# First maxima of the second attention inside the last batch of the first, with the keys' stack over the low query parts

## What was changed

The two normalisations, the transposition and the products of `B0` stand at steps 1, 7 and 10 of `A2` (before: 11, 17, 20). The maxima of the first 15 tiles of `B0`, their split and their transposition stand at steps 25 to 39 of `A2`, the places where the loop `A1` has the maxima of the next batch (before: all of them behind the 40 steps of `A2` and ahead of its output product). `KS` lies over `QL`, the low parts of heads 0 to 7, and the expert weights `W1` over `QH` of heads 8 to 15, so a group of `KS` is loaded together with its group of `QS`. The wait of TensorE and ScalarE for the weights of the routed block stands at their first use in the last batch of the second attention (before: ahead of the second attention).

```diff
--- before.py
+++ after.py
@@ -278,7 +278,7 @@
 ROTATED = {"q": 0, "qr": 1, "k": 4, "kr": 5}
 PLAIN = {"q": 0, "k": 4}
 
-SECOND_NORM_STEP, SECOND_TURN_STEP, SECOND_OPERAND_STEP = 11, 17, 20
+SECOND_NORM_STEP, SECOND_TURN_STEP, SECOND_OPERAND_STEP = 1, 7, 10
 
 
 def nothing(n):
@@ -287,8 +287,10 @@
 
 def before_second(n):
 
+    m, is_second = max_of(n)
     return (["hT"] * (n == SECOND_TURN_STEP)
-            + [x for x, later in ROTATED.items() if n == SECOND_OPERAND_STEP + later])
+            + [x for x, later in ROTATED.items() if n == SECOND_OPERAND_STEP + later]
+            + [f"max{m}"] * (is_second and n < ST_TILES) + ["turn0"] * (n == ST_TILES - 3))
 
 
 def first_following(n):
@@ -449,16 +451,16 @@
             [("PS", [P, PS_RING, 512], F32)],
 
             [("under_hidden", [P, FULL_RING * 512], F32), ("XE", [P, EXPERTS, TILES, C], F32)])
-        QH, QL, QS, KS, W1, W2, _, W1H, _, G = shared(
+        QH, QL, QS, W1, KS, W2, _, W1H, _, G = shared(
 
             [("QH", [P, HEADS, T], F32R), ("QL", [P, HEADS, T], F32R)],
 
-            [("QS", [P, HEADS, T], BF16), ("KS", [P, HEADS, T], BF16),
-             ("W1", [P, EXPERTS, FFN], F32), ("W2", [P, EXPERTS * FT, C], F32)],
-
-            [("under_stacks", [P, HEADS * T], F32), ("W1H", [P, EXPERTS, FFN], F32R)],
-
-            [("under_stacks_too", [P, HEADS * T], F32), ("G", [P, B, CHOICES, TILES, C], F32)])
+            [("QS", [P, HEADS, T], BF16), ("W1", [P, EXPERTS, FFN], F32),
+             ("KS", [P, HEADS, T], BF16), ("W2", [P, EXPERTS * FT, C], F32)],
+
+            [("under_stacks", [P, HEADS * T // 2], F32), ("W1H", [P, EXPERTS, FFN], F32R)],
+
+            [("under_stacks_too", [P, HEADS * T // 2], F32), ("G", [P, B, CHOICES, TILES, C], F32)])
         VH, VL, VS, W1Lb, spots, iota, ids, over, number, inside, place, fits, base = shared(
 
             [("VH", [P, TILES, HEADS, P], F32R), ("VL", [P, TILES, HEADS, HD_A], F32R)],
@@ -630,7 +632,7 @@
                                                       [sem(f"bank{k}_free") for k in range(WORK_BANKS)]),
                                       attention_names, first_following, [*(f"v{k}" for k in LATE_BEFORE), "out",
                                                                          *(f"v{k}" for k in LATE_AFTER)],
-                                      before_second, FIRST_MAXIMA + ["v", "out"],
+                                      before_second, ["v", "out"],
                                       dict(scores=ST_TILES, probs=ST_TILES, low=ST_TILES, causal=2 * ST_TILES, pv=ST_TILES, y=HEADS, summed=HEADS,
                                            inverse=HEADS // 2 * TILES, rows=HEADS // 2 * TILES),
                                       dict(probs=ST_BANKS, low=FULL_RING, pv=P_RING, y=PV_BANKS, rows=2 * TILES), 3,
@@ -735,13 +737,12 @@
 
                 sp.wait_ge(A2.scores.sem, A2.scores.at(0, PAIR_TILES * (g + 1)))
                 stack_queries(B0, g)
+                stack_keys(B0, g)
+            for g in range(GROUPS):
 
                 rows = QS[STACK:SHIFT_ROW, GROUP * g:GROUP * g + GROUP, :].rearrange("p h (i c) -> p (h i) c", c=HALF)
                 sp.dma_start(rows, ksel[0:SHIFT_ROW - STACK, 0:1, :].to_broadcast(
                     [SHIFT_ROW - STACK, GROUP * T // HALF, HALF])).then_inc(last_rows, 16)
-            for g in range(GROUPS):
-                sp.wait_ge(A2.scores.sem, A2.scores.at(0, PAIR_TILES * (GROUPS + g + 1)))
-                stack_keys(B0, g)
             for h in range(HEADS):
 
                 k = h % GROUP
@@ -1378,13 +1379,19 @@
                         if name == "q":
                             B0.work.wait_copied(pe, 0, "hT")
                         product(B0, 0, name, w, hT[:, :])
-
-            def second_maxima():
-                first_maxima(B0, stacks, lambda m: stacked(B0, 0, groups_at(m)))
+                m, is_second = max_of(n)
+                if is_second and n < ST_TILES:
+                    stacked(B0, 0, groups_at(m))
+                    max_scores(B0, 0, f"max{m}", m, stacks)
+                if n == ST_TILES - 3:
+                    turn_max(B0, 0, "turn0", 1)
+
+            def values_of_second():
                 small_values(B0, 0, BWv)
+                B0.work.wait_copied(pe, 0, "turn0")
 
             pe.wait_ge(loaded_b, 16 * 5)
-            first_attention(A2, 0, None, second_operands, second_maxima, lambda: None)
+            first_attention(A2, 0, None, second_operands, values_of_second, lambda: None)
 
             pe.wait_ge(last_rows, 16 * (GROUPS + HEADS))
 
@@ -1393,11 +1400,12 @@
                     if n == ROUTE_TURN_STEPS[k]:
                         turn_rows(M0, k, k)
                 if n == LOGITS_STEP:
+
+                    pe.wait_ge(loaded_moe, 16 * 6)
                     logits(M0, range(B - 1))
                 if n == COUNT_STEP:
                     count(M0, ROUTED, 0)
 
-            pe.wait_ge(loaded_moe, 16 * 6)
             small_attention((B0, B1, B2), second_products, ROTATED, BWv, BWo, lambda: None, first_routing)
 
             for k in range(B - 1):
@@ -1639,6 +1647,9 @@
                 if n == EXP_STEP:
                     routing_exp(M0, ROUTED)
                 e = n - WEIGHT_STEP
+                if e == 0:
+
+                    act.wait_ge(loaded_moe, 16 * 6)
                 if 0 <= e < EXPERTS:
                     nc.scalar.activation(w1_low_part(e), W1[:, e, :], ACT.Copy).then_inc(w1_rounded, 1)
                 if 0 <= e - 2 < EXPERTS:
@@ -1652,8 +1663,6 @@
 
             act.wait_ge(loaded_b, 16 * 5)
             attention(A2, 0, HD_A ** -0.5, 1, before_second)
-            act.wait_ge(loaded_moe, 16 * 6)
-
             act.wait_ge(zeroed, 2)
             small_values(B0, 0)
             small((B0, B1, B2), True, first_routing)
@@ -2008,9 +2017,15 @@
                     for k in range(3):
                         if n == SECOND_OPERAND_STEP + 4 * w + 1 + k:
                             operand(B0, 0, b_step, w, k, False)
+                m, is_second = max_of(n)
+                if is_second and n < ST_TILES:
+                    row_maxima(B0, 0, f"max{m}", m)
+                if n == ST_TILES - 5:
+                    split_maxima(B0, 0, b_step, 0, "max")
+                if n == ST_TILES - 3:
+                    turned(B0, 0, "turn0", 0)
 
             attention(A2, 0, step, 1, before_second, None)
-            first_maxima(B0, b_step)
             A2.work.wait_ready(dve, 0, "out")
             v.tensor_tensor(batch(X, B - 1), batch(X, B - 1), tokens(A2, "out"), ALU.add
                             ).then_inc(free(A2, "out"), 1)
```

## The program it belongs to

```python
def _layernorm(x, axis=-1, eps=1e-05):
    m = jnp.mean(x, axis=axis, keepdims=True)
    v = jnp.var(x, axis=axis, keepdims=True)
    return (x - m) / jnp.sqrt(v + eps)
...
    def _L0_attn_ref(x, w_kv_down, w_kv_up, w_q, w_out):        # 16 heads of 64, x is 4 x 512 x 128
        ...
        latent_kv = x @ w_kv_down
        kv = latent_kv @ w_kv_up
        k, v = (kv[..., :HD], kv[..., HD:])
        ...
        q = (x @ w_q).reshape(Bx, Tx, N_HEAD, HEAD_SIZE)
        scale = HEAD_SIZE ** (-0.5)
        att = jnp.einsum('bqhd,bkhd->bhqk', q, k) * scale
        causal = jnp.tril(jnp.ones((Tx, Tx), dtype=bool))
        att = jnp.where(causal, att, -jnp.inf)
        att = jax.nn.softmax(att, axis=-1)
        y = jnp.einsum('bhqk,bkhd->bqhd', att, v)
        y = y.reshape(Bx, Tx, HD)
        return y @ w_out
    ...
        def block_forward(x, ln1_g, ln1_b, Wqkv, Wproj, ln2_g, ln2_b, Wgate, W1, b1, W2, b2):
            ...
            h = layernorm(x, ln1_g, ln1_b)
            qkv = (h @ Wqkv).reshape(Bb, Tt, H, 3 * hd)         # 16 heads of 8
            ...
            q, k = (rope(q), rope(k))
            scores = jnp.einsum('bqhd,bkhd->bhqk', q, k) / math.sqrt(hd)
            ...
            probs = jax.nn.softmax(scores, axis=-1)
            attn = jnp.einsum('bhqk,bkhd->bqhd', probs, v).reshape(Bb, Tt, d) @ Wproj
            x = x + attn
            ...                                                 # top-2 routing, 8 experts, scatter, gather
            return x + moe.reshape(Bb, Tt, d)
...
    x = L0_attn_x
    x = x + _L0_attn_ref(_layernorm(x, axis=-1), L0_attn_w_kv_down, L0_attn_w_kv_up, L0_attn_w_q, L0_attn_w_out)
    x = x + _L0_ffn_ref(_layernorm(x, axis=-1), ...)
    x = x + _L1_attn_ref(_layernorm(x, axis=-1), ...)           # 16 heads of 8
    x = x + _L1_ffn_ref(_layernorm(x, axis=-1), ...)
    return x
```

## The kernel as it stood

| | |
|---|---|
| median of three runs | 1156.86 us (1156.01 to 1164.57) |
| profiled execution | 1155.11 us, span 1153.3 us |
| TensorE matmul busy | 953.8 us (83%) |
| VectorE busy | 868.8 us (75%) |
| ScalarE busy | 581.5 us (50%) |
| GpSimd busy | 561.2 us (49%) |
| chain that ended last | TensorE 53%, VectorE 28%, issue 7%, GpSimd 4%, DMA 3%, ScalarE 3% |

### Its profile

One profiled execution on the slowest core, in us unless ns is written; L12 is line 12 of the kernel. 1 busy time (PEld: TensorE's weight loads), 2 busy tenths in 40 slices (PEclk: granted clock), 3 DMA queues, 4 the chain that ended last, 5 costly groups with the idle time before them and its releaser, 6 DMA issues.

```text
span 1153.3 us, 20027 instructions
## 1 busy us (share of the span) xinstructions
PE 953.8 (83%) x6292; PEld 638.8 (55%) x6324; DVE 868.8 (75%) x2224; ACT 581.5 (50%) x1034; POOL 561.2 (49%) x939
## 2 busy tenths in 40 slices
PE   5899999999999998867888887853981578788888
PEld 2477777777777776745454544422880335354435
DVE  2889987998699869996887989853114599887953
ACT  3367755775677564732454544541630145455551
POOL 2088738873787477841434343314606543443320
PEclk9999999999999998977998988955995599999999
DMA  5000000000000000263313131003312531313101
GB/s 149 1 1 1 1 1 1 0 0 0 1 0 0 0 20 1 58 124 124 79 41 89 31 99 58 10 10 29 73 46 58 134 79 42 99 32 90 42 1 37
DMA packets 60663, 47.99 MB, mean 42 GB/s; under 512 B 14332, under 2 KB 56992, under 8 KB 60576
## 3 DMA queue, kind: packets, MB, share of 16 engines
q1 hardware_dynamic: 57888, 42.40, 13.9%
q0 software_dynamic: 2688, 4.54, 2.5%
HBM read 33.70 MB, written 12.58 MB: 40 GB/s over the span
## 4 chain that ended last, share of the span: by engine, by line
PE 53%; DVE 28%; issue 7%; POOL 4%; DMA 3%; ACT 3%; SPq 2%; another core or an unknown queue 1%; DVEq 0%; ACTq 0%; POOLq 0%
PE work L947 9%; PE scores L985 7%; PE values L1007 7%; PE work L956 6%; DVE MX L1759 6%; PE values L1021 5%; PE scores L981 3%; PE work L1134 3%; DVE sums L1806 3%; PE values L1345 2%; PE scores L986 2%; DVE yT L1802 2%; DVE QS L1783 2%; DVE MX L1755 2%; DMA KS<-k_pieces 1%
## 5 line engine op out<-in xcount | busy, mean ns | idle before, releaser
L1501 ACT ACTIVATE PS<-scores 128x512 f32<-128x512 f32 x320 | 186.4, 599 | 175.0 <-PE scores L981 173.0
L840 POOL TENSOR_SCALAR_AFFINE_SELECT PS<-PS 128x256 f32<-128x256 f32 (+1 forms) x320 | 117.5, 375 | 246.3 <-ACT PS L1501 244.6
L832 POOL TENSOR_TENSOR PL<-full,PH 128x512 fp32r<-128x512 f32 x160 | 205.4, 1284 | 29.3 <-POOL full L820 28.8
L1759 DVE TENSOR_REDUCE MX<-work 128x1 f32<-128x512 f32 (+2 forms) x384 | 177.0, 505 | 43.4 <-PE work L958 42.8
L956 PE MATMUL work<-KS,QS 72*128 72x512 bf16 (+3 forms) x512 | 147.5, 331 | 38.0 <-DMA KS<-k_pieces 22.3
L1476 ACT ACTIVATE full<-scores 128x512 f32<-128x512 f32 x160 | 95.5, 597 | 108.2 <-PE scores L986 75.1
L981 PE MATMUL scores<-QS,KS 108*128 108x384 bf16 (+3 forms) x512 | 130.0, 317 | 21.1 <-ACT PS L1501 10.6
L1751 DVE CUSTOM_DVE_ANT_0 work<-work,causal 128x128 f32<-128x128 f32 (+3 forms) x256 | 120.1, 501 | 29.7 <-PE work L956 28.0
L820 POOL TENSOR_SCALAR_AFFINE_SELECT PH<-PH 128x256 fp32r<-128x256 f32 (+1 forms) x160 | 60.7, 380 | 140.9 <-ACT PH L1477 140.3
L1806 DVE RECIPROCAL sums<-sums 128x128 f32<-128x128 f32 x128 | 120.6, 943 | 0.0
L958 PE MATMUL work<-causal,identb 128*128 128x128 bf16 x512 | 104.8, 235 | 0.0
(11 more groups left out here) (213 smaller groups left out, 2054.1 us busy)
## 6 DMA issues: line engine op xcount, KB each, us to landing
QS<-q_pieces SPq DMA_DIRECT2D x96, 96.0 KB
KS<-k_pieces SPq DMA_DIRECT2D x96, 96.0 KB
k_pieces<-piece SPq DMA_DIRECT2D x40, 128.0 KB, 2.4
q_pieces<-piece SPq DMA_DIRECT2D x24, 128.0 KB, 2.4
W<-in_w SPq DMA_DIRECT2D x1, 2048.0 KB, 8.1
exp_out<-sums SPq DMA_DIRECT2D x8, 256.0 KB, 2.3
rows_home<-yT SPq DMA_DIRECT2D x4, 256.0 KB, 2.3
out<-X SPq DMA_DIRECT2D x4, 256.0 KB, 2.3
```

Of the source, the lines that this page charges most:

```text
L832: nc.gpsimd.tensor_tensor(PL[:, n % P_RING, :], full[:, n % FULL_RING, :], PH[:, n % P_RING, :].bitcast(F32), ALU.subtract).then_inc(s.low ...
L840: nc.gpsimd.affine_select(blocks, blocks, [[0, blocks.shape[1]], [1, P]], ALU.is_ge, nought, base=0, channel_multiplier=-1).then_inc(s.cau ...
L1501: nc.scalar.activation(PS[:, n % PS_RING, :], st[n % ST_BANKS][:, :], ACT.Exp, scale=HD_S ** -0.5).then_inc(s.probs.sem, 1)
L1759: last = v.tensor_reduce(MX[:, g % 2, i, h % GROUP:h % GROUP + 1], src[:, c:c + w], AX_X, ALU.max, negate=True)
```

## Timing with the edit

Change in run time: -0.97%.

Over twelve runs of each, the median went from 1162.04 to 1151.03 us; the ratio is 0.9903, with a 95% interval of 0.9878 to 0.9927, which is 8.5 to 14.2 us. The profiled execution took 1151.08 us, with a span of 1149.3 us. So the time is judged by the medians, and the stretch that was changed by its own landmarks.

The account below looks back on a forecast made before the run. VectorE was taken as the bound where the change acts. 6 us from the earlier output product plus 1 to 2 us from its shorter time made 7 to 8 of 1156.9 us: 1149 us, range 1140 to 1157.

Parts of the forecast that it names:

- The main cause, and the sum: Before the second attention: output product follows the last division at once, 6 us saved, plus 1 to 2 us; sum 7 to 8.
- The last division: End of the first attention's last batch: some 12 us of work put ahead moves it from 512 to about 518 us.
- where the room came from: VectorE, 405 to 425 us: earlier norms and split fill its 7.9 us of idle time, all but 2 us counted on.
- The output product: Behind the last division: starts at once instead of at 524.1 us, and loses 1 to 2 us of its 8.15 us.
- The estimate of 4 us for the product at the full clock: Output product: 4 us at full clock instead of 8.15 at half; 1 to 2 us of that counted.
- the prediction's two terms: After the last division: the output product starts at once, and its 8.15 us shrink by 1 to 2 us.
- The weights: Ahead of the second attention: the expert weights' load, waited for until about 532 us, would hide all gain unless its wait moved.
- The way to a slower kernel: Last batch: keys' stack late at step 25, or VectorE holds TensorE at each of the last 15 steps; near 1170 us.

## Afterwards

### Why the prediction was right, and which of its steps were not

**The main cause, and the sum.** The prediction said that the maxima of the second attention's first 15 tiles, in series between the last division and the output product, would leave that place, and that this is worth 7 to 8 us. It is the cause: with the maxima alone put back behind the 40 steps, and all the rest of the change kept, the kernel took 1162.13 us, 1.0008 of the time before (0.9982 to 1.0033), and the first scores of the second attention started 128.4 us after the last batch began; with the change they start after 118.5 us, before it after 127.2. The other parts only make room for this one: together, without it, they gained nothing. The gain at this landmark is 8.7 us; that of the medians is 11.0 us, with an interval of 8.5 to 14.2 us. Behind the landmark the traces took 621 to 632 us to their end, a scatter larger than the gain, so the 2.3 us between the two are not explained and need no cause of their own. Predicted were 1149 us from 1156.9; measured was the step from 1162.04 to 1151.03, ratio 0.9903 (0.9878 to 0.9927), just within 1%. The mechanism was right, but that 1149 lies so near to 1151.03 is in part luck: the forecast started from the median of three runs, 5 us under that of twelve, and its gain was some 3 us too small.

**The last division.** It was said to move back by 6 us, from 512 to 518 us, for some 12 us of work put ahead of it. It ended at 515.50 us, and counted from the start of the batch it moved by 4.7 us. The work was about 12.4 us, so that term was right: 21 reductions of 10.4 us, 0.7 us of split, and a copy of 1.2 us, as VectorE's rows show (the split is left out):

```profile
L1768 DVE TENSOR_REDUCE MX<-work 128x1 f32<-128x512 f32 x6 | 3.8, 640 | 0.0
...
L1768 DVE TENSOR_REDUCE MX<-work 128x1 f32<-128x384 f32 x6 | 3.1, 517 | 0.0
...
L1764 DVE TENSOR_REDUCE MX<-work 128x2 f32<-128x512 f32 x3 | 1.9, 645 | 0.0
L1768 DVE TENSOR_REDUCE MX<-work 128x1 f32<-128x128 f32 x6 | 1.6, 272 | 0.0
...
L1792 DVE COPY QS<-work 12x2048 bf16<-12x2048 bf16 x1 | 1.2, 1230 | 0.0
```

**The step that failed: where the room came from.** The prediction paid for this work with VectorE's idle time from 405 to 425 us, of which it counted on all but 2 us. That time was filled (18.6 of 20 us busy, before 12.1), but it came back: from 425 to 435 us VectorE was busy for 4.6 us only, since TensorE had stood 2.4 us for the split of the maxima and 1.6 us for the new norms, its granted clock was 0.88 from 415 to 425 us and 0.78 in the next ten, and VectorE waited for its next maxima, once for 3.3 us. Over 405 to 445 us VectorE was idle for 8.6 us before and for 7.7 us after. So the earlier steps gave almost nothing, as the kernel with the maxima put back behind shows: with the earlier steps and without the maxima its last division ended no sooner, 109.4 us after the batch's start against 107.1.

The largest part of the room that the runs show came from a waste that a busy share hides. Before, from 485 to 504 us, VectorE had nothing but reciprocals and products in turn. Here are two of its products, and then the subtractions of GpSimd that ran beside them, in the trace before:

```profile
489.27 1.34 DVE L1802 TENSOR_TENSOR yT<-yT,sums 128x128 f32<-128x128 f32 x1
...
491.51 1.35 DVE L1802 TENSOR_TENSOR yT<-yT,sums 128x128 f32<-128x128 f32 x1
...
511.68 0.29 DVE L1802 TENSOR_TENSOR yT<-yT,sums 128x128 f32<-128x128 f32 x1
```

```profile
489.18 1.28 POOL L832 TENSOR_TENSOR PL<-full,PH 128x512 fp32r<-128x512 f32 x1 [0.18 <-ACT PH L1477]
...
491.42 1.29 POOL L832 TENSOR_TENSOR PL<-full,PH 128x512 fp32r<-128x512 f32 x1 [0.18 <-POOL full L820]
```

Each product took 1.34 us and ended 0.15 us after the subtraction did; behind GpSimd's last one the same product took 0.29 us. With the subtraction cut to 32 of 512 columns, which leaves out most of the low parts, the products' mean fell from 747 to 324 ns. The loops of the two engines ran in step: all nine products from 485 to 504 us met a subtraction and took 1.06 to 1.35 us. The Trainium skill says in "SBUF — State Buffer", section "Who interferes with whom", that a VectorE instruction with two inputs in SBUF and a GpSimd instruction that reads SBUF exclude each other for the whole instruction; these rows agree. With the maxima between them the products fell from 24.3 us (maxima behind) to 19.2 us; in the three executions with the maxima inside they took 16.7 to 19.2 us, in the three with the maxima behind 23.9 to 24.3. That the loops no longer ran in step is read from these rows, and no run forced it. Putting the maxima inside thus cost the last division 2.4 us for 12.4 us of work, of which the shorter products gave back 5.1 us. A further 2.6 us had been waits for ScalarE's copies of the sums when the maxima stood behind, and these are gone with the maxima inside:

```profile
L1808 DVE RECIPROCAL sums<-sums 128x128 f32<-128x128 f32 x32 | 30.2, 942 | 2.6 <-ACT sums L1492 2.6
```

The remaining 2.3 us, nearly all of it shorter times of VectorE's other instructions, is not traced piece by piece.

**The output product.** It was to start "at once" after the last division and to lose 1 to 2 of its 8.15 us, by a shorter time at the half clock. Both terms were wrong, and they nearly cancelled. It started at 512.08 us, 3.4 us before the last division ended, since each quarter of it waits only for its own tokens; and it took 10.32 us, not less. The granted clock in steps of 2 us in the trace after:

```profile
508.00:510.00 2.00, 0.46 (x5) 1.00 0.31 49
510.00:512.00 2.00, 0.00 (x0) 0.84 0.85 245
512.00:514.00 2.00, 1.92 (x9) 0.50 1.04 389
514.00:516.00 2.00, 2.00 (x11) 0.50 1.07 370
516.00:518.00 2.00, 2.00 (x12) 0.50 1.04 330
518.00:520.00 2.00, 2.00 (x19) 0.95 1.05 293
```

TensorE had run dry for 3.6 us, the clock fell to half just before the product began, and six of its ten microseconds ran at the half clock. Before, the clock had been at half since about 502 us, but TensorE was busy without a pause from 519.2 us on, and the clock rose 2 us after the product's start at 524.08 us, as the trace before shows:

```profile
524.00:526.00 2.00, 2.00 (x11) 0.50 1.06 301
526.00:528.00 2.00, 2.00 (x20) 0.99 1.05 289
```

The estimate of 4 us for the product at the full clock took 8.15 us as a time at the half clock, from a row that ends at 525 us, though all but 2 us of it had run at the full one; with the whole product at the full clock it took 7.16 us in the kernel with the maxima behind. From the last division's end to the first scores it was 6.7 us, where the prediction's two terms gave 6.2 to 7.2.

**The weights.** The prediction held that the load of the expert weights, which ended at about 532 us, would hide all of the gain if its wait stayed. With both waits put back in the changed kernel the first scores started at 525.79 us instead of 522.22, or 1.9 us later when counted from the batch's start (one execution). The end of the load was read as fixed, but it hung on what the same queue had to issue before it: before, that queue issued the constant rows of the keys' stack from 500 us on and the load ran from about 515 us; after, these rows were out by 496 us and the load started with the last values, at 508 us. The queue's own rows (start, time of issuing, what) show it, first before, then after:

```profile
500.21 13.56 SPq L748 DMA_DIRECT2D KS<-ksel  x16
...
514.86 0.43 SPq L755 DMA_DIRECT2D W<-in_w  x1
```

```profile
481.83 13.83 SPq L749 DMA_DIRECT2D KS<-ksel  x16
...
508.43 0.43 SPq L756 DMA_DIRECT2D W<-in_w  x1
```

The moved waits alone, in the kernel before, left the first scores 127.8 us after the batch's start: the waits held nothing by themselves there, since the output product ended when the load did.

**The way to a slower kernel.** The stack of keys was feared to be late at step 25. It was late by 1.0 us only, and in the kernel with norms and operands three steps later by 4.1 us; that one still started the second attention 119.3 us after the batch's start, 0.8 us behind the change. The delay at step 25 was mostly made up: the products of the division took 16.7 us there instead of 19.2; what made up the rest is open. TensorE's last values did slip, as was feared: they ended 103.8 us after the batch's start, 99.4 before. But VectorE was busy for 26.5 of the 27 us from 485 to 512 us, so its own work, and not the values, set the last division.

### What to carry to other kernels

Work that stands in series between two stages delays the next stage by its length, and may cost little in the steady part even of an engine that is 97% busy (here 12.4 us of work cost 2.4 us): look at the durations of single instructions first, for a busy engine may be standing in a wait for another one. Two engines whose loops have nearly the same period can meet in the same pair of instructions in every round, as nine products in a row did here; if those two wait for each other, each round pays for it. The end of a load is no constant: ask what stands before it in its queue, and whether the change moves that too.

### What the runs showed of the hardware

A 128 x 128 product of two FP32 operands in SBUF on VectorE took 0.29 us alone and up to 1.35 us beside a GpSimd subtraction of 1.28 us, ending 0.15 us after it; the reciprocal, with one operand, stayed at 0.94 us. The profile counts the longer time as busy, which was not expected, nor was its size over the whole kernel, some 40 us: 128 products took 81.1 us before, 76.4 us after, and 38.5 us with the short subtraction, as the three kernels' rows of the whole span show (before, with the reciprocals first; after; short subtraction):

```profile
L1806 DVE RECIPROCAL sums<-sums 128x128 f32<-128x128 f32 x128 | 120.6, 943 | 0.0
L1802 DVE TENSOR_TENSOR yT<-yT,sums 128x128 f32<-128x128 f32 x128 | 81.1, 634 | 1.7
```

```profile
L1811 DVE TENSOR_TENSOR yT<-yT,sums 128x128 f32<-128x128 f32 x128 | 76.4, 597 | 1.3
```

```profile
L1803 DVE TENSOR_TENSOR yT<-yT,sums 128x128 f32<-128x128 f32 x128 | 38.5, 301 | 1.6
```
